# Layer 1: k and v as pairs of float16, their product as three float16 matmuls

**Profile.** How to read it: one execution, slowest core, us unless ns; L and a number is a source line. 1 busy time by engine, 2 the same in 40 slices (tenths; PEclk the granted TensorE clock), 3 DMA queues, 4 the chain that set the end, 5 groups by cost and what they waited for, 6 DMA issues and landing times. The chain is left out here.

```text
span 3861.5 us, 72992 instructions
## 1 busy us (share of the span) xinstructions
PE 3420.9 (89%) x29584; PEld 2056.8 (53%) x29584; DVE 2084.5 (54%) x2899; ACT 1600.8 (41%) x1584; POOL 1298.8 (34%) x1040
## 2 busy tenths in 40 slices
PE   6999967888888888889699999999999999969991
PEld 3444424444444444445367766776667667744440
DVE  5666657787877878887222543255324633441114
ACT  4232316766666766677122332233223322311114
POOL 3010117888887878889100011001001100000001
PEclk9999978999999999999899999999999999989995
DMA  5333231112222121221687677668766786432337
GB/s 198 130 146 125 98 137 56 46 60 90 70 87 94 45 106 56 96 76 45 217 304 245 254 253 257 244 237 272 272 219 227 274 283 218 156 109 92 104 120 315
DMA packets 200300, 621.08 MB, mean 161 GB/s; under 512 B 22517, under 2 KB 78453, under 8 KB 172329
## 3 DMA queue, kind: packets, MB, share of 16 engines
q1 hardware_dynamic: 172032, 517.51, 38.6%
q0 software_dynamic: 27584, 98.57, 6.7%
q10 hardware_dynamic: 360, 0.37, 0.0%
HBM read 446.14 MB, written 169.86 MB: 160 GB/s over the span
## 5 line engine op out<-in xcount | busy, mean ns | idle before, releaser
L587 POOL TENSOR_TENSOR exp_lo<-exp 128x1024 bf16<-128x1024 f32 x512 | 1015.0, 2010 | 217.4 <-ACT exp L843 216.8
L898 DVE TENSOR_REDUCE max_parts<-ps_s 128x1 f32<-128x512 f32 x1024 | 655.2, 682 | 203.0 <-PE ps_s L678 195.9
L843 ACT ACTIVATE exp<-ps_x,score_scale 128x1024 f32<-128x1024 f32 x512 | 558.7, 1108 | 133.1 <-PE ps_x L700 124.8
L1253 PE MATMUL ps_x<-x_pair,w_qkv_high 128*128 128x512 f16 x1536 | 460.8, 382 | 32.6 <-DMA x_pair<-x_low 29.6
L678 PE MATMUL ps_s<-k_int,q_int 128*128 128x512 bf16 x1024 | 357.7, 400 | 82.0 <-DVE max_parts L898 51.6
L1284 PE MATMUL ps_x<-rows_of_x,tap_band 64*64 64x256 f32 x7680 | 427.4, 380 | 0.9 <-issue 0.9
L1476 DVE STREAM_TRANSPOSE conv<-conv_of_x 128x1024 f32<-128x1024 f32 x96 | 185.0, 1928 | 399.4 <-ACT conv_of_x L1410 397.4
L700 PE MATMUL ps_x<-q_int,k_int 128*128 128x512 bf16 x1024 | 321.7, 397 | 79.4 <-ACT x_high_stage L818 38.9
L1464 DVE STREAM_TRANSPOSE rows_of_x<-qkv 128x1024 f32<-128x1024 f32 x96 | 190.3, 1982 | 357.4 <-ACT qkv L1368 243.7
L1284 PEld LDWEIGHTS ps_x<-rows_of_x,tap_band 64*64 64x64 f32 x7680 | 318.0, 133 | 107.0 <-issue 4.7
L716 PE MATMUL ps_o<-v_int,exp 128*128 128x65 bf16 x4096 | 329.0, 196 | 40.8 <-DVE o_t L929 35.9
(11 more groups left out here) (156 smaller groups left out, 5274.3 us busy)
## 6 DMA issues: line engine op xcount, KB each, us to landing
x_pair<-x_high SPq DMA_DIRECT2D x96, 1024.0 KB, 5.1
x_pair<-x_low SPq DMA_DIRECT2D x96, 1024.0 KB, 8.1
tap_band<-tap_table_scr SPq DMA_DIRECT2D x384, 170.0 KB, 3.5
qk_scr<-qkv_stage SPq DMA_DIRECT2D x64, 512.0 KB, 2.6
k_relu_t_scr<-k_relu_t POOLq DMA_DIRECT2D x64, 512.0 KB, 7.3
k_relu_t_back<-k_relu_t_scr SPq DMA_DIRECT2D x64, 512.0 KB, 7.7
v_scr<-qkv_stage SPq DMA_DIRECT2D x32, 512.0 KB, 2.6
q_pair<-qk_scr SPq DMA_DIRECT2D x32, 512.0 KB, 4.6
```

The source lines that it names most:

```text
L587: nc.gpsimd.tensor_tensor(ex_lo[j][:], ex[j][:], ex[j][:].bitcast(BF16)[:, 1::2], ALU.subtract).then_inc(lo_made, 1)
L843: nc.scalar.activation(ex[j][:], flat(xslot(b, key, first)[:]), ACT.Exp, scale=keep["score_scale"][:]).then_inc(x_evac, 1)
L898: nc.vector.tensor_reduce(part[h % 2][:, u // 2, u % 2:u % 2 + 1], ps_s[u % 2][:], AX.X, ALU.max).then_inc(s_max, 1)
L1253: last = nc.tensor.matmul(slot(key)[:, half, :], wt[u % 2][:, t, :], xt[m % 2][:, t, half * HALF:(half + 1) * HALF], start=(t == 0 and i = ...
```

**Old kernel.**

- median of three runs: 3860.77 us (3854.51 to 3862.11)
- the profiled execution: time, span: 3863.29 us, 3861.5 us
- TensorE matmuls busy (PE): 3420.9 us, 89%
- VectorE busy (DVE): 2084.5 us, 54%
- ScalarE busy (ACT): 1600.8 us, 41%
- layer 1, 1950 to 2150 us: PE busy, DMA share: 196.01 of 200 us, 0.77
- layer 1, 2950 to 3150 us: PE busy, DMA share: 196.47 of 200 us, 0.75
- the products of k and v (L1314): busy: 138.2 us

**Reference program.**

```python
qkv = jnp.einsum('oc,bchw->bohw', w_qkv, x)
qkv_ms = jnp.concatenate([qkv, _aggreg(qkv, w_dw, w_pw)], axis=1)   # 5x5 depthwise, then 8x8 pointwise
# _relu_linear_att:
q, k, v = relu(q), relu(k), v
v1 = jnp.concatenate([v, ones], axis=2)
vk = jnp.einsum('bhdn,bhen->bhde', v1, k)          # the product that is changed
out = jnp.einsum('bhde,bhen->bhdn', vk, q)
out = out[:, :, :-1] / (out[:, :, -1:] + EPS_ATT)
# then a projection, a batch norm and the residual
```

**Change tried.** relu(k) and v, which ScalarE copied out of PSUM as float32, are now copied as float16 high parts; VectorE then reads the same PSUM slot again, subtracts the high part and writes a float16 low part. The slot is free when VectorE is done. Each product becomes high x high, high x low and low x high, in one accumulation. The pair of k has the bytes that the float32 k had.

```diff
-        kT = [sb(f"k_relu_t{i}", [P, NB, P]) for i in range(2)]
-        kTl = [sb(f"k_relu_t_back{i}", [P, NB, P]) for i in range(2)]
-        vT = [sb(f"v_t{i}", [P, NB, VK]) for i in range(2)]
+        kT = [sb(f"k_relu_t{i}", [P, 2, N], FP16) for i in range(2)]
+        kTl = [sb(f"k_relu_t_back{i}", [P, 2, NB, P], FP16) for i in range(2)]
+        vT = [sb(f"v_t{i}", [P, 2, NB, VK], FP16) for i in range(2)]
...
+        def halved(key):
+
+            return key[0] in ("turn", "point") and key[1] % 3 != Q
+
+        def by_dve(key):
+            return key[0] in DVE_KINDS or halved(key)
...
                     n = ring[key] - RING
                     if n >= 0:
                         former = held[n]
-                        if former[0] in DVE_KINDS:
+                        if by_dve(former):
                             pe.wait_ge(dve_evac, dve_no[former] + 1)
...
                     for i in range(NB):
-                        last = nc.tensor.matmul(ps_kv[:, 0:VK], kTl[n % 2][:, i, :], vT[b % 2][:, i, :],
-                                                start=(i == 0), stop=(i == NB - 1))
+                        for m, (kp, vp) in enumerate(((0, 0), (0, 1), (1, 0))):
+                            last = nc.tensor.matmul(ps_kv[:, 0:VK], kTl[n % 2][:, kp, i, :], vT[b % 2][:, vp, i, :],
+                                                    start=(i == 0 and m == 0), stop=(i == NB - 1 and m == 2))
                     last.then_inc(kv_ready, 1)
...
-                    nc.scalar.activation(kT[n % 2][:].rearrange("p i c -> p (i c)"), flat(slot(key)[:]), ACT.Relu).then_inc(act_evac, 1)
+                    nc.scalar.activation(kT[n % 2][:, 0, :], flat(slot(key)[:]), ACT.Relu).then_inc(kv_high, 1)
...
-                    nc.scalar.activation(vT[n % 2][:, :, 0:P], flat(slot(key)[:]).rearrange("p (i c) -> p i c", c=P),
-                                         ACT.Copy).then_inc(act_evac, 1)
+                    nc.scalar.activation(vT[n % 2][:, 0, :, 0:P], flat(slot(key)[:]).rearrange("p (i c) -> p i c", c=P),
+                                         ACT.Copy).then_inc(kv_high, 1)
...
+                def low_k(key, n):
+
+                    dve.wait_ge(kv_high, half_no[key] + 1)
+                    nc.vector.scalar_tensor_tensor(kT[n % 2][:, 1, :], flat(slot(key)[:]), 0.0, kT[n % 2][:, 0, :],
+                                                   ALU.max, ALU.subtract).then_inc(dve_evac, 1)
+
+                def low_v(key, n):
+
+                    dve.wait_ge(kv_high, half_no[key] + 1)
+                    nc.vector.tensor_tensor(vT[n % 2][:, 1, :, 0:P], flat(slot(key)[:]).rearrange("p (i c) -> p i c", c=P),
+                                            vT[n % 2][:, 0, :, 0:P], ALU.subtract).then_inc(dve_evac, 1)
...
+                            elif key[0] == "turn" and key[1] % 3 == K:
+                                low_k(key, 16 * (key[1] // 3) + key[2])
+                            elif key[0] == "turn":
+                                low_v(key, prod_no["prod", 0, key[1] // 3, key[2]])
+                            elif key[0] == "point" and key[1] % 3 == K:
+                                low_k(key, 16 * (key[1] // 3) + 8 + key[2])
+                            elif key[0] == "point" and key[1] % 3 == V:
+                                low_v(key, prod_no["prod", 1, key[1] // 3, key[2]])
                             elif key[0] == "prod":
                                 mask_kv(*key[1:])
```

More of the change, by code:

```diff
@@ L1052, in linear_attention @@
         kv_ready = sem("d_kv_ready")
+        kv_high = sem("d_kv_high")
         kv_masked = sem("d_kv_masked")
@@ L1090, in linear_attention @@
         DVE_KINDS = ("out", "back")
-        ring, act_no, dve_no, prod_no, out_no, back_no = {}, {}, {}, {}, {}, {}
+        def halved(key):
+            return key[0] in ("turn", "point") and key[1] % 3 != Q
+        def by_dve(key):
+            return key[0] in DVE_KINDS or halved(key)
+        ring, act_no, dve_no, prod_no, out_no, back_no, half_no = {}, {}, {}, {}, {}, {}, {}
         held = []
@@ L1098, in linear_attention @@
             held.append(key)
-            if key[0] in DVE_KINDS:
+            if by_dve(key):
                 dve_no[key] = len(dve_no)
@@ L1102, in linear_attention @@
                 act_no[key] = len(act_no)
+            if halved(key):
+                half_no[key] = len(half_no)
             if key[0] == "out":
@@ L1123, in _ @@
                 for i in range(2):
-                    last = nc.gpsimd.memset(vT[i][:].rearrange("p a b -> p (a b)"), 1.0)
+                    nc.gpsimd.memset(vT[i][:, 0].rearrange("p a b -> p (a b)"), 1.0)
+                    last = nc.gpsimd.memset(vT[i][:, 1].rearrange("p a b -> p (a b)"), 0.0)
                 last.then_inc(cleared, 1)
@@ L1135, in store_k @@
                     n = 16 * j + 8 * half + b
-                    pool.wait_ge(act_evac, act_no[("point", 3 * j, b) if half else ("turn", 3 * j, b)] + 1)
+                    pool.wait_ge(dve_evac, dve_no[("point", 3 * j, b) if half else ("turn", 3 * j, b)] + 1)
                     pool.dma_start(io["k_scr"][half, j, b], kT[n % 2][:].rearrange("p i c -> p (i c)")).then_inc(k_stored[n % 2], 16)
@@ L1184, in load_k @@
                     sp.wait_ge(k_stored[kept % 2], 16 * (kept // 2 + 1))
-                    sp.dma_start(kTl[n % 2][:].rearrange("p i c -> p (i c)"), io["k_scr"][half, j, b]).then_inc(k_back[n % 2], 16)
+                    sp.dma_start(kTl[n % 2][:].rearrange("p a i c -> p (a i c)"), io["k_scr"][half, j, b]).then_inc(k_back[n % 2], 16)
                 def load_taps(m):
@@ L1309, in products @@
                     pe.wait_ge(k_back[n % 2], 16 * (n // 2 + 1))
-                    pe.wait_ge(act_evac, act_no[("point", 3 * j + 1, b) if half else ("turn", 3 * j + 1, b)] + 1)
+                    pe.wait_ge(dve_evac, dve_no[("point", 3 * j + 1, b) if half else ("turn", 3 * j + 1, b)] + 1)
                     if n > 0:
@@ L1680, in build @@
     io["tap_table"] = scratch("tap_table_scr", (48 * TABLE + 64,))
-    io["k_scr"] = scratch("k_relu_t_scr", (2, CT, B, P, N))
+    io["k_scr"] = scratch("k_relu_t_scr", (2, CT, B, P, 2 * N), FP16)
     io["att_high"] = scratch("att_high_scr", (B, P, 2 * CT, N), FP16)
```

**Effect.** New time over old: 0.9973, so close to no change.

The changed kernel takes 3850.75 us (median of 14 runs, 3841.67 to 3859.7), the kernel before 3859.31 us in the same comparison: a ratio of 0.9973, 95% interval 0.9962 to 0.9984, which is 10.4 us less (8.6 us between the two medians).

What follows compares the result with a forecast made beforehand. TensorE was taken to set the pace of layer 1's linear attention. The 32 products in V steps, 0.46 us less each, save 15 us, with perhaps 2 us named for Q units; predicted 3846 us, range 3834 to 3858.

Steps and rivals of the forecast that it cites:

- the V units' term: V steps of layer 1's linear attention: 32 products, each 0.46 us less with only TensorE in the way, 15 us saved.
- The price of a product: Product of k and v on TensorE: 24 float16 matmuls at 61 ns, 1.5 instead of 1.96 us, weight loads hidden.
- The Q units give next to nothing back: Q steps: the chain to the next qkv holds no product; about 28 of 32 give nothing, perhaps 2 us in all.
- VectorE's 128 low parts fit into its idle time: VectorE: 128 low parts of about 1.23 us; in Q steps behind the division, with 3.24 us idle before the transpose.
- The strongest way to the other side: Q steps: low parts enter the chain, 28 steps grow by 1.23 us, 34 us against 15 saved, about 3880 us; slower 0.08.

**Why the prediction had the direction right, and which step was off in size.**

The main cause: a product takes 1.50 instead of 1.96 us of TensorE, and this shortens the kernel only where no other chain sets the pace. That is so in six of the eight products of a V unit (the four V units got 9.7 us shorter) and in about the first of a Q unit (the four Q units 1.6 us); the low parts, the float16 remainders of k and v that VectorE now computes, cost the K units 1.4 us. The forecast was 3846 us, 15 us less; measured were 3850.75 us and 10.4 us less by the ratio. The 15 us are the V units' term alone: the 2 us that the forecast named for the Q units were not added, and with them its own terms make 17 us.

- **The price of a product, 0.46 us less with the weight loads hidden: right.** It was scaled from 512-column float16 matmuls to 61 ns for each of 24 matmuls with weights of their own, 1.5 us (the three matmuls that it read, 0.64 us, give 60 ns). Measured are 1.50 us, or 62.5 ns each. The Trainium skill, "FP8 and Floating Point Precision", section "TensorE Precision Notes", says that true FP32 makes four passes, of all high and low combinations. The traces agree: three float16 matmuls a block took 1.50 us, four 2.00 us, the float32 one 1.96 us. By its time, the change drops one of four passes, the low x low one. The Trainium skill, "TensorE: Matmul & The Clock Gate", section "Back-to-back issue gap", gives about 81 ns for a load and matmul pair at 128 columns, by which 24 pairs would take 1.94 us or more (an estimate) and nothing would be gained. Here the trace disagrees, with 62.5 ns at 144 columns, and the measurement decides.
- **The Q units give next to nothing back: right.** The forecast was 2 us of gain in all, measured are 1.6. The chain from ScalarE's copy of qkv through VectorE's transpose and division to the next qkv matmul kept its 6.6 us, and a wait of TensorE of 0.52 us ahead of that matmul took the place of the saving. With VectorE's transpose moved behind the division in both kernels the change was worth 18.1 us (3850.19 to 3832.05 us), and the steps of the Q units got 10.6 us shorter by it instead of 1.6; with a fourth matmul put into the Q units' products, 0.5 us each, those units grew by 2.0 us in all rather than by 16.
- **All 32 products of the V units earn 0.46 us, "where nothing but TensorE is in the way", 15 us: wrong, and most of the miss.** The eight steps of the first V unit, for one, got 2.5 us shorter (79.92 to 77.40 us), not 3.7. In the six steps whose product has a pointwise block behind it the trace gives 0.41 us each, as that block takes 0.05 us longer than before; 24 x 0.41 = 9.8 us, and the V units gave 9.7. That these agree so well is in part luck, as the rest ran both ways: the last two products of a unit, up to the convolution, earned 0.03 to 0.21 us in three units and lost 1.0 us in the second (5.65 to 6.64 us), where the eighth ran at a lower clock. The eighth waits for its k from DRAM, whose load cannot start until the sixth has freed the buffer. The kernel before shows these waits too, 6.6 us in five products, four of them the last of a V unit, so here more than TensorE was in the way from the start. When that load was made early, the wait went (3843.33 us for the changed kernel, 3854.66 us for the kernel before), but the V units still differed by only 2.53 us. Behind it stands a second wait: all products share one PSUM bank, and the eighth starts when VectorE has masked the seventh out of it, a mask that is now queued behind two low parts (TensorE waits 1.44 us for it instead of 0.49). This is read from the traces; no run removed it.
- **VectorE's 128 low parts fit into its idle time: right for the Q units, not quite elsewhere.** They took 1.21 us each. The forecast looked at Q steps only. With all of them cut to an eighth, the Q units stayed as they were (96.2 us in the third) and three K units got 0.46 us shorter each (89.13 to 88.67 us). So they cost 1.4 us that the forecast did not have, beside the queued mask at the end of the V units.
- **The strongest way to the other side, Q steps longer by a low part:** it did not happen. The low part of v begins when the division ends and is done long before the next transpose, ahead of which VectorE is still idle for 2.67 us.

Why the pointwise block behind a float16 product takes 0.05 us more stays open; no run was made for it. Float16 matmuls ahead of it do not explain it by themselves: behind the float16 matmuls of qkv it took 1.79 us in the kernel before (2491.95 to 2493.74) and 1.78 us in the changed one (2488.11 to 2489.89).

**What to carry to other kernels.**

When a busy engine is made faster, count the saving place by place: in each kind of step, ask which chain releases the next instruction, and leave out the places whose chain doesn't hold the shortened work, the last steps of a unit above all, where the loads and the masks of the previous items are no longer covered by other matmuls. A saving that has turned into a wait can be had afterwards by shortening that chain: here the order of two VectorE instructions was worth 9 us to the kernel before and almost 19 to the changed one, by the medians. Work moved to an engine with idle time is paid for where its queue runs in order ahead of something short that another engine waits for.

**What the runs showed of the hardware that was not expected.**

In two of the four V units of the changed kernel, the second and the third, the last product took nearly twice its time. TensorE's timeline at the end of the second, and then the same stretch in windows (stretch; its length; busy us and instructions of PE, PEld, DVE, ACT and POOL; granted clock, DMA share, GB/s):

```profile
2440.69 1.66 PE L1327 MATMUL ps_kv<-v_t,k_relu_t_back 128*128 128x144 f16 x24
...
2444.46 2.94 PE L1327 MATMUL ps_kv<-v_t,k_relu_t_back 128*128 128x144 f16 x24 [2.11 <-DMA k_relu_t_back<-k_relu_t_scr]
2447.33 2.96 PE L1296 MATMUL ps_x<-rows_of_x,tap_band 64*64 64x256 f32 x44
```

```profile
2440.00:2442.00 2.00, 2.00 (x29) 1.99 (x28) 1.05 (x2) 1.94 (x2) 0.00 (x0) 1.00 1.04 438
2442.00:2444.40 2.40, 0.35 (x6) 0.16 (x3) 1.64 (x3) 0.00 (x0) 0.53 (x1) 1.00 0.93 376
2444.40:2446.00 1.60, 1.54 (x15) 1.54 (x16) 0.00 (x0) 0.00 (x0) 0.00 (x0) 0.57 0.48 189
2446.00:2447.30 1.30, 1.30 (x12) 1.11 (x10) 0.00 (x0) 0.00 (x0) 0.00 (x0) 0.50 0.02 6
```

Behind a wait of 2.11 us the granted clock was 0.57 and then 0.50, the lower level of 1.2 GHz, and the time from the product to the convolution was 2.87 us (2444.46 to 2447.33). In the first V unit it was 1.61 us at a clock of 1.00. In the second V unit of the kernel before TensorE had waited 1.37 us, and the clock stayed at 1.00:

```profile
2445.81 2.13 PE L1314 MATMUL ps_kv<-v_t,k_relu_t_back 128*128 128x144 f32 x16
2449.31 2.23 PE L1314 MATMUL ps_kv<-v_t,k_relu_t_back 128*128 128x144 f32 x16 [1.37 <-DMA k_relu_t_back<-k_relu_t_scr]
2451.46 4.82 PE L1284 MATMUL ps_x<-rows_of_x,tap_band 64*64 64x256 f32 x84
```

The wait's length alone does not decide it: in the same execution of the changed kernel waits of 2.12 us (first V unit) and 2.13 us (fourth) left the clock at 1.00. A wait of 2.10 us at the end of the last three K units was followed by a lower clock in the first and third of them before, and in the first alone after. So a wait of TensorE for DMA could also cost the clock of the work behind it, and did so in some places and not in others. The second V unit gained 1.9 us where the first gained 2.5. The third ran its last product at the lower clock in both kernels (waits of 2.63 us before, 3.95 us after).
